# Two depthwise convolutions: first-conv taps on TensorE as 16 tiles of 32x32, second conv accumulated in PSUM, its products added on GpSimd

**Profile.** How to read it: one execution, slowest core, us unless ns; L and a number is a source line. 1 busy time by engine, 2 the same in 40 slices (tenths; PEclk the granted TensorE clock), 3 DMA queues, 4 the chain that set the end, 5 groups by cost and what they waited for, 6 DMA issues and landing times.

```text
span 568.4 us, 4497 instructions; the slowest of 8 cores (557.2 to 568.4 us)
## 1 busy us (share of the span) xinstructions
PE 471.3 (83%) x1450; PEld 274.4 (48%) x1450; DVE 542.9 (96%) x399; ACT 337.3 (59%) x383; POOL 230.5 (41%) x175
## 2 busy tenths in 40 slices
PE   0998697997989789888978979897996979949556
PEld 0765473654636355543635537363562636425222
DVE  5986899999999999999999999999999999999996
ACT  3747766477566747666835676557746655644212
POOL 2415242535525443542626334443643544332430
PEclk9999999898989998988997979999798988988978
DMA  8944765666856866776756757846653665573311
GB/s 176 333 143 78 139 121 106 142 155 147 210 124 148 189 143 154 154 168 155 160 135 149 161 139 174 192 111 138 137 132 74 134 148 125 121 163 86 111 74 74
DMA packets 23094, 81.35 MB, mean 143 GB/s; under 512 B 2832, under 2 KB 2848, under 8 KB 23072
## 3 DMA queue, kind: packets, MB, share of 16 engines
q0 software_dynamic: 12816, 46.67, 43.7%
q1 hardware_dynamic: 10256, 34.41, 18.0%
HBM read 17.63 MB, written 16.78 MB: 61 GB/s over the span
## 4 chain that ended last, share of the span: by engine, by line
DVE 69%; issue 20%; DMA 4%; PE 3%; ACT 2%; SPq 0%; ACTq 0%; DVEq 0%; POOLq 0%
DVE acc L743 37%; DVE acc L726 32%; PE acc L288 3%; DMA acc<-side 2%; DMA xring<-in_x 2%; PE prod L384 1%; ACT side L501 1%; SPq L225 0%; ACT edge L453 0%; ACT xhi L443 0%; ACT acc L488 0%; ACT acc L464 0%; ACT gain L524 0%; DVE xring L781 0%; PE prod L332 0%
## 5 line engine op out<-in xcount | busy, mean ns | idle before, releaser
L743 DVE SCALAR_TENSOR_TENSOR acc<-mix,prm,acc 128x1024 f32<-128x1024 f32 x167 | 307.2, 1846 | 4.8 <-DMA acc<-side 2.3
L726 DVE SCALAR_TENSOR_TENSOR acc<-xring,prm,acc 128x1008 f32<-128x1008 f32 (+2 forms) x193 | 238.8, 1260 | 12.5 <-PE acc L288 6.7
L817 POOL DMA_DIRECT2D acc<-side x89 | 81.6, 917 | 281.5 <-ACT side L501 246.2
L384 PE MATMUL prod<-acc,w_all 128*128 128x512 f32 x256 | 142.2, 709 | 57.0 <-ACT mix L477 43.1
L366 PE MATMUL prod<-edge,w1e 128*128 128x512 f32 x256 | 125.1, 607 | 13.6 <-ACT edge L453 13.5
L501 ACT ACTIVATE side<-mix,prm 128x1024 f32<-128x1024 f32 x89 | 100.4, 1140 | 47.9 <-DMA acc<-side 47.9
L384 PEld LDWEIGHTS prod<-acc,w_all 128*128 128x128 f32 x256 | 57.0, 229 | 139.7 <-issue 76.7
L453 ACT ACTIVATE edge<-acc,bn 128x1024 f32<-128x1024 f32 x32 | 38.4, 1201 | 117.0 <-DVE acc L726 117.0
L804 POOL TENSOR_TENSOR xlo<-xring,xhi 128x1088 fp32r<-128x1088 f32 (+1 forms) x32 | 80.9, 2527 | 19.5 <-ACT xhi L443 19.5
L832 POOL TENSOR_TENSOR xring<-xring,gain 128x1024 f32<-128x1024 f32 x30 | 80.2, 2673 | 16.6 <-ACT gain L515 16.6
L366 PEld LDWEIGHTS prod<-edge,w1e 128*128 128x128 f32 x256 | 48.9, 193 | 53.7 <-issue 27.8
(11 more groups left out here) (54 smaller groups left out, 249.0 us busy)
## 6 DMA issues: line engine op xcount, KB each, us to landing
acc<-side POOLq DMA_DIRECT2D x89, 512.0 KB, 4.9
xring<-in_x SPq DMA_DIRECT2D x32, 512.0 KB, 6.8
out<-xring SPq DMA_DIRECT2D x30, 512.0 KB, 3.2
out<-xring SPq DMA_DIRECT2D x4, 256.0 KB, 2.0
w1x<-in_w_t SPq DMA_DIRECT2D x1, 256.0 KB, 14.1
w1e<-in_w_t SPq DMA_DIRECT2D x1, 256.0 KB, 13.5
w_all<-in_w_t SPq DMA_DIRECT2D x1, 256.0 KB, 15.2
prm<-in_params SPq DMA_DIRECT2D x1, 32.0 KB, 1.8
```

Source lines behind the costliest of these rows:

```text
L384: mm = nc.tensor.matmul(prod[:, u, :], w2_all[:, cc, o * P:(o + 1) * P], acc2_of(k, cc)[:, half * HALF:(half + 1) * HALF], start=(cc == 0) ...
L726: nc.vector.scalar_tensor_tensor(out=acc, in0=x_rows(k, c, top + dy, rows, col + dx, cols), scalar=prm[:, at:at + 1], in1=acc, op0=ALU.mul ...
L743: nc.vector.scalar_tensor_tensor(out=acc, in0=mix_rows(k, c, tap), scalar=prm[:, at:at + 1], in1=acc, op0=ALU.mult, op1=ALU.add).then_inc( ...
L817: pool.dma_start(out=acc2_of(k, c), in_=side[:, c, :], accum_op=ALU.add).then_inc(sides_added[c], 16)
```

**Timings so far.**

| what | value |
|---|---|
| measured time, median of 3 (range) | 567.79 us (566.06 to 568.07) |
| span of the profiled execution, slowest core | 568.4 us |
| VectorE (DVE) busy | 542.9 us, 96%, 399 instructions |
| TensorE matmul (PE) busy | 471.3 us, 83%, 1450 |
| ScalarE (ACT) busy | 337.3 us, 59%, 383 |
| GpSimd (POOL) busy | 230.5 us, 41%, 175 |
| chain that ended last | DVE 69%, issue 20%, DMA 4%, PE 3% |
| spans of the cores | 557.2 to 568.4 us |
| granted TensorE clock, both dies | 0.933 and 0.927 |
| DMA bytes: accumulating queue, plain queue | 46.67 MB, 34.41 MB |

**Task.**

```python
edge = relu(bn(dwconv3x3(x, edge_w), ...))              # first conv, one 3x3 filter a channel
avg = mean(x, axis=(2, 3))
att = sigmoid(relu(avg @ fc1_w.T) @ fc2_w.T)            # a factor for each image and channel
fused = concatenate([x * att[:, :, None, None], edge], axis=1)
out = einsum('bchw,oc->bohw', fused, fusion_w) + fusion_b[...]
out = bn(out, ...)
out = dwconv3x3(out, deform_w)                          # second conv
out = einsum('bchw,oc->bohw', out, balance_w) + balance_b[...]
return bn(out, ...) * x
```

**Patch.**

- x is loaded a second time, as `xspread`: partition group j of 32 holds chunk j // 2, half j % 2 of the strip with a row above and below, and the four groups of 32 channels lie one after another along the free axis. TensorE is used as 16 tiles of 32x32: tile (j, m) multiplies channel group m of quad j by a 32x32 diagonal of taps, all in float32, unsplit. Four taps of both chunks are done so (all nine in strip 0); VectorE does the other five of both.
- x and its weights are no longer split; the fusion product is all float32, four matmuls a unit in place of eight.
- Second conv: ScalarE writes the centre to `total` and makes four products a chunk (three buffers; with the centre five), GpSimd adds these into `total`, and VectorE does four taps: the first reads `total` and writes `acc2` in PSUM, the last writes `y` in SBUF. The accumulating DMAs are gone.
- `acc2` takes two PSUM banks, so `prod` has two banks in place of four, used in turn by all groups of products. VectorE's second conv runs two strips behind (k-2), and `gain` is made in halves.
- The last two strips have fewer GpSimd adds: two a chunk, then one.

```diff
-SIDE_COUNTS = [(3, 3)] * (TOTAL - 2) + [(2, 1), (1, 1)]
-PE_COUNTS = [(0, 6), (3, 0)] + [(5, 0)] * (TOTAL - 2)
+QUAD = 32
+QUADS = P // QUAD
+HALO_ROWS = HALF_ROWS + 2
+PE_ORDER = [(0, 0), (0, 1), (1, 0), (-1, 0), (1, 1), (0, -1), (-1, -1), (-1, 1), (1, -1)]
+PE_COUNTS = [9] + [4] * (TOTAL - 1)
+SUM_ORDER = [(0, 0), (0, -1), (0, 1), (-1, 0), (-1, -1), (-1, 1)]
+SUM_COUNTS = [5] * (TOTAL - 2) + [3, 2]
+TURNS = [(2, 0), (2, 0), (2, 0), (2, 0), (1, 0), (2, 1), (1, 1), (2, 1), (1, 0), (2, 1), (1, 1), (2, 1)]
+TURNS += [(1, c) for _ in TAPS_3X3 for c in range(CHUNKS)]
+LAST_TURNS = [(2, c) for c in range(CHUNKS) for _ in TAPS_3X3]
+PRODUCTS = 3
...
+            def load_spread(k):
+                if not exists(k):
+                    return
+                if exists(k - 2):
+                    sp.wait_ge(acc1_begun, k - 1)
+                for j in range(QUADS):
+                    c, half = j // 2, j % 2
+                    top = (k % STRIPS) * ROWS + half * HALF_ROWS - 1
+                    skip, stop = int(top < 0), min(HALO_ROWS, HEIGHT - top)
+                    channels = x[k // STRIPS, c * P:(c + 1) * P, top + skip:top + stop, :]
+                    sp.dma_start(
+                        xspread[j * QUAD:(j + 1) * QUAD, k % 2, :, skip * WIDTH:stop * WIDTH],
+                        channels.rearrange("(m i) h w -> i m (h w)", i=QUAD)).then_inc(spread_loaded[k % 2], 16)
...
+            def conv(k):
+                if not exists(k):
+                    return
+                if k == 0:
+                    pe.wait_ge(diags_ready, 1)
+                pe.wait_ge(spread_loaded[k % 2], 16 * QUADS * (k // 2 + 1))
+                for c in range(CHUNKS):
+                    if exists(k - 1):
+                        pe.wait_ge(edge_ready[c], k)
+                taps = pe_taps(k)
+                for n, (dy, dx) in enumerate(taps):
+                    for m in range(QUADS):
+                        for j in range(QUADS):
+                            c, half = j // 2, j % 2
+                            top = int(first(k) and half == 0 and dy < 0)
+                            rows = HALF_ROWS - top - int(last(k) and half == 1 and dy > 0)
+                            col, cols = max(0, -dx), WIDTH - abs(dx)
+                            into = in_rows(acc1[m * QUAD:(m + 1) * QUAD, c, half * HALF:(half + 1) * HALF])
+                            of = in_rows(xspread[j * QUAD:(j + 1) * QUAD, k % 2, m, :])
+                            weight = diags[j * QUAD:(j + 1) * QUAD, m * 9 + TAPS_3X3.index((dy, dx)), :]
+                            mm = nc.tensor.matmul(
+                                into[:, top:top + rows, col:col + cols], weight,
+                                of[:, 1 + top + dy:1 + top + dy + rows, col + dx:col + dx + cols],
+                                start=(n == 0), stop=(n == len(taps) - 1))
+                mm.then_inc(acc1_begun, 1)
+
+            def bank(kind, k, u=0):
+                n = PLACE[kind, k, u]
+                if n >= 2:
+                    pe.wait_ge(group_taken, n - 1)
+                return prod[:, n % 2, :]
...
             def step(k):        # TensorE
+                if k:
+                    conv(k + 1)
+                w1(k, UNITS[0])
+                w1(k, UNITS[1])
+                w1(k, UNITS[2])
+                squeeze(k + 1)
+                w1(k, UNITS[3])
+                excite(k + 1)
+                for u in range(4):
+                    w2(k - 2, u)
...
             def step(k):        # ScalarE
+                if k:
+                    edge_out(k, 0)
+                    edge_out(k, 1)
+                gain_out(k - 3, 3)
+                begin_total(k - 1, 0)
+                for n in (1, 2):
+                    product_out(k - 1, 0, n)
+                sum_x(k + 4, 0)
+                mix_out(k, UNITS[0])
+                for n in (3, 4, 5):
+                    product_out(k - 1, 0, n)
+                begin_total(k - 1, 1)
+                mix_out(k, UNITS[1])
+                product_out(k - 1, 1, 1)
+                sum_x(k + 4, 1)
+                mix_out(k, UNITS[2])
+                hide(k + 1)
+                product_out(k - 1, 1, 2)
+                mix_out(k, UNITS[3])
+                attend(k + 1)
+                product_out(k - 1, 1, 3)
+                gain_out(k - 2, 0)
+                product_out(k - 1, 1, 4)
+                gain_out(k - 2, 1)
+                product_out(k - 1, 1, 5)
+                gain_out(k - 2, 2)
...
+            def conv2_op(k, c, n):      # VectorE
+                taps = dve_taps2(k)
+                tap = taps[n]
+                if n == 0:
+                    dve.wait_ge(total_begun[c], k + 1)
+                    if SUM_COUNTS[k] > 1:
+                        dve.wait_ge(product_added, adds(k, c) + SUM_COUNTS[k] - 1)
...
+                into = y[:, k % 2, c, :] if n == len(taps) - 1 else acc2[:]
+                before = total_of(k, c) if n == 0 else acc2[:]
                 nc.vector.scalar_tensor_tensor(
+                    out=in_rows(into), in0=mix_rows(k, c, tap), scalar=tap_of(2, tap, c), in1=in_rows(before),
+                    op0=ALU.mult, op1=ALU.add).then_inc(acc2_step[c], 1)
...
+            def add_product(k, c, n):   # GpSimd
+                if not (exists(k) and n < SUM_COUNTS[k]):
+                    return
+                at = adds(k, c) + n - 1
+                if n == 1:
+                    pool.wait_ge(total_begun[c], k + 1)
+                else:
+                    pool.wait_ge(product_added, at)
+                pool.wait_ge(product_ready, at + 1)
+                into = total_of(k, c)
+                nc.gpsimd.tensor_tensor(into, into, product[:, at % PRODUCTS, :], ALU.add).then_inc(product_added, 1)
...
             def step(k):        # GpSimd
+                for n in (1, 2):
+                    add_product(k - 1, 0, n)
+                times_x(k - 3, 0)
+                for n in (3, 4, 5):
+                    add_product(k - 1, 0, n)
                 times_x(k - 3, 1)
+                for n in (1, 2, 3, 4, 5):
+                    add_product(k - 1, 1, n)
```

More of the change, by code:

```diff
@@ L68, in dve_taps2 @@
[L68 to L79, removed]
@@ new lines, with exists, first, last @@
+TURNS += [(1, c) for _ in TAPS_3X3 for c in range(CHUNKS)]
+LAST_TURNS = [(2, c) for c in range(CHUNKS) for _ in TAPS_3X3]
+SETUP_STEPS = 11
+PRODUCTS = 3
+def exists(k):
+    return 0 <= k < TOTAL
+def first(k):
+    return k % STRIPS == 0
+def last(k):
+    return k % STRIPS == STRIPS - 1
+def pe_taps(k):
+    return PE_ORDER[:PE_COUNTS[k]]
+def dve_taps1(k):
+    return [t for t in TAPS_3X3 if t not in pe_taps(k)]
+def sum_taps(k):
+    return SUM_ORDER[:SUM_COUNTS[k]]
+def dve_taps2(k):
+    return [t for t in TAPS_3X3 if t not in sum_taps(k)]
@@ new lines, with groups_of_step, end_of @@
+UNITS = [0, 2, 1, 3]
+def groups_of_step(k):
+    of = [("w1", k, u) for u in UNITS] if exists(k) else []
+    if exists(k + 1) and first(k + 1):
+        of[3:3] = [("squeeze", k + 1, 0)]
+        of += [("excite", k + 1, 0)]
+    of += [("w2", k - 2, u) for u in range(4)] if exists(k - 2) else []
+    return of
+GROUPS = [("squeeze", 0, 0), ("excite", 0, 0)] + [g for k in range(TOTAL + 2) for g in groups_of_step(k)]
+PLACE = {g: n for n, g in enumerate(GROUPS)}
+def end_of(kind, k):
+    return max(PLACE[kind, k, u] for u in range(4)) + 1
@@ L86, in build, with taken, mix_done, adds @@
+def taken(kind, k, u=0):
+    return PLACE[kind, k, u] + 1
+def mix_done(k, c):
+    return max(taken("w1", k, 2 * c), taken("w1", k, 2 * c + 1))
+def adds(k, c):
+    return CHUNKS * sum(SUM_COUNTS[j] - 1 for j in range(k)) + c * (SUM_COUNTS[k] - 1)
 def build(nc: bass.Bass, x, params, w1_t, w2_t, fc1_t, fc2_t, out):
-    f32, f32r = mybir.dt.float32, mybir.dt.float32r
+    f32 = mybir.dt.float32
     ACT, ALU = mybir.ActivationFunctionType, mybir.AluOpType
@@ L183, in sides_before, with steps1, steps2 @@
[L183 to L188, removed]
         def loads(k):
             return 16 * (k // RING + 1)
[L193 to L197, removed]
+        def steps1(k):
+            return sum(len(dve_taps1(j)) for j in range(k))
+        def steps2(k):
+            return sum(len(dve_taps2(j)) for j in range(k))
@@ L199, in tap_of @@
         def tap_of(conv, tap, c):
             dy, dx = tap
[L201 to L206, removed]
+            at = TAPS + ((conv - 1) * 9 + (dy + 1) * 3 + dx + 1) * CHUNKS + c
+            return prm[:, at:at + 1]
@@ L228, in last_half @@
[L228 to L244, removed]
@@ new lines, in store, with store_last @@
+            def store(k, c):
+                sp.wait_ge(out_ready, 2 * k + c + 1)
+                i, at = k // STRIPS, (k % STRIPS) * SIZE
+                sp.dma_start(out_images[i, :, c, at:at + SIZE], x_flat(k, c)).then_inc(x_stored, 16)
+            def store_last(u):
+                sp.wait_ge(last_out_ready, u + 1)
```

(158 more changed lines are left out.)

535 lines of the change are left out of this document (149 added, 386 removed).

**Effect.** New time over old: 0.9115, so faster.

| | before | after |
|---|---|---|
| time, median of 4 runs (range) | 567.63 us (566.06 to 568.07) | 516.80 us (515.12 to 520.16) |
| ratio to before, 95% interval | | 0.9115 (0.9079 to 0.915) |
| span of the profiled execution | 568.4 us | 513.3 us |
| VectorE busy | 542.9 us, 96% | 391.6 us, 76% |
| TensorE busy | 471.3 us, 83% | 434.8 us, 85% |

The kernel is 8.8% faster.

A forecast was written before the change was run, and what follows sets the result against it. The prediction took VectorE, 96% busy, to bound the kernel before and GpSimd to set the step after. Fourteen steps of about 30.5 us, 427 us, plus 98 us for start and end gave 525 us, range 485 to 635.

The forecast's parts named there:

- the place of the second conv's sum: VectorE's second conv: two SBUF inputs let GpSimd block it, mean 1.85 us against 1.28 alone; afterwards only each chunk's first operation.
- saving of up to 11 us a strip: VectorE, per strip: 18 operations in 22.7 us when nothing blocks them, in place of 22 in 33.6 us.
- The tiles overlap: TensorE: if a tap's 16 tiles run at once, four taps add about 4 to 5 us, 26 us a strip.
- strongest way to the other side: TensorE: tiles don't overlap, 64 matmuls cost 28 us or more, 50 us a strip, about 800 us; no separate chance given.
- The step that failed: Each middle strip: GpSimd sets the step, about 30.5 us with waits; fourteen such steps are 427 us.
- The mis-sized term: GpSimd, per strip: eight adds and two products at 2.67 us, 26.7 us, about 29 us with two VectorE operations let in.
- the engines come out nearly level: Per strip after the change: VectorE 22.7 us, GpSimd about 29, TensorE 26, ScalarE about 21.
- The other term that missed: Outside the fourteen steps: 98 us, 43 for start and first step and 55 for the end.
- the second read of x: Loading x a second time: it comes new with the change and lies off the path; no size given.
- The weaker rival: GpSimd, nearly always busy, starves the two blocked VectorE operations: step of 38 us, 630 us; no separate chance given.

The follow-up runs named there:

- run 106: Not a run label: 106 counts operations. That run is the changed kernel with the second conv summed in SBUF again, 581.58 us in one run.

**Why the prediction was right in its sum, and where its steps missed.**

The prediction said 525 us, 485 to 635, and faster with 0.60. The kernel takes 516.8 us, 8.8% less than before. That the sum came within 8 us is partly luck: two errors of 31 and 43 us, told below, had opposite signs.

**What paid: the place of the second conv's sum.** The prediction read from the trace before that VectorE's second-conv operations, with both inputs in SBUF, stood still while GpSimd ran, and that only the first of each chunk would do so after. This is the main cause of the measured outcome. With the sum put back into SBUF, and nothing else undone, the kernel took 581.6 us in one run in place of 516.8, more than the 568.0 us of the kernel before beside it. In that run 106 operations went from 1.28 us to a mean of 2.3 us and GpSimd's adds from 2.47 to 3.00 us, while the first conv's, one input in PSUM, stayed at 1.25. The kernel before shows the same in its own trace: 167 such operations at a mean of 1.85 us, where one alone takes 1.28, are 95 us of standing still; after the change 32 operations at 2.17 us are 29 us.

What this shows is that the rest of the change gains nothing without the sum in PSUM. It doesn't show that the sum in PSUM alone would have given the 51 us: the kernel before with only that moved was not run, and the 65 us hold with GpSimd's 118 adds in the kernel, which it did not have before. Nor was the unsplit x tried by itself. It took 61.1 us of rounding work off GpSimd, and some of TensorE's: the x half of the fusion product was 176.5 us of matmuls before and is 121.0 us after.

The Trainium skill, SBUF — State Buffer, section "SBUF: two separate sides", states that VectorE with two SBUF inputs and GpSimd take a shared pair of ports by an exclusive lock, held for the whole instruction. The traces agree in kind: in the run with the sum in SBUF one operation of each came every 3.31 us. In size they are a little kinder: alone the two take 1.28 and about 2.36 us, 3.64 in a row.

**Fewer VectorE operations: a small part.** The prediction's saving of up to 11 us a strip had both reasons, fewer operations and operations that don't stand still, in one number. The 15 steps between the first and the last `edge` took 27.4 us each in place of 32.5, 5 us less. With one tile tap in place of four, VectorE had 378 conv operations, more than the 360 of before, and the kernel still took 530.9 us beside 566.2, one run of each. The three taps that TensorE took over are thus worth about 14 us with the sum in PSUM, though they spare VectorE 85 us of busy time (391.6 against 477.0 us): TensorE, not VectorE, sets the step of the changed kernel.

**The tiles overlap.** The prediction's strongest way to the other side was that they would not, with about 800 us. Sixty-four float32 tile matmuls take 4.44 us a strip, 1.11 us a tap, against 0.86 us for one float32 matmul of the whole array; the prediction had 4 to 5 us. Its price for the other case was too low by its own numbers: 64 matmuls of two passes at 0.45 us are 57.6 us, and not 28, a step of 79 us and not 50. It depends on the order of the instructions: with the taps innermost, so that consecutive matmuls go to one tile, the same 64 took 54 to 58 us and the kernel 1,461.6 us. The Trainium skill, TensorE: Matmul & The Clock Gate, section "Measured speedup vs the span model", gives 10.6 times for 16 tiles of 32x32; no run here has that comparison; the two orders, in float32 and both at a granted clock of 1.00, differ by 57.87 / 4.44 = 13 times.

**The step that failed: who sets the step.** The prediction had GpSimd set it, at 30.5 us. It is TensorE, which the prediction had at 26 us and so behind GpSimd: 26.67 us in the middle of the kernel, 25.2 us of matmuls without a gap and 1.44 us in which it waits for `edge`. Three runs show it. GpSimd's adds at half their width left the step at 26.67 us. A fifth tap on TensorE, which takes two operations from VectorE, made the step 1.05 us longer and the kernel 14.7 us slower. `edge` moved ahead of a `gain` half on ScalarE took the wait away and gave 12.8 us, 504.0 us in all. The mis-sized term is GpSimd's: the prediction took 2.67 us, the mean length of one operation, for the distance of two. Records of consecutive operations overlap; in the changed kernel two adds in a row take 4.8 us, and ten operations need 24 us, not 26.7. The trace before held this: an operation of 2.68 us began at 272.25 and the next at 274.60, 2.35 us later. The step from 29 us for GpSimd to 30.5 "with waits" had no row behind it. That the engines come out nearly level was right: in two middle steps of 26.67 us TensorE was busy 25.2 us, GpSimd 23.5 and 25.5, VectorE 22.1 and 23.4, ScalarE 20.5.

**The other term that missed: start and end.** The prediction gave them 98 us, 43 up to the second step and 55 behind the last. They took 68.4 us (the tiles of strip 2 begin there) and 60.6 us, 129 in all, while the 14 steps between took 384 us and not 427. The two errors, +31 and -43 us, nearly cancel, which is why the sum came out near the time. The prediction called the second read of x off the path; at the start it is on it. The tiles of strip 0 wait for that copy until 21.6 us, and their nine taps end only at 40.8 us. Before the change `edge` of strip 0 began at 22.5 us.

**The weaker rival: GpSimd starving VectorE.** It did not come, though GpSimd was busy 220 of the 240 us from 160 to 400. VectorE's longest blocked operation was 3.30 us, against 8.23 us before; even with the whole sum in SBUF it was 3.40 us. What differs is that each add waits for a semaphore of the one before it, which leaves a moment between them; that this is the reason is argued, not tried.

**What to carry to other kernels.**

When VectorE and GpSimd work side by side, look at where each VectorE operation's inputs lie before counting operations: here an operation with one input in PSUM cost 1.28 us and the same with both in SBUF 2.3 us, and 106 of them decided between 8.8% faster and, in one run, 2.4% slower. After a large cut to the busiest engine, count the next one's queue by the distance of its instructions, not by their mean lengths, and look at the last wait in its loop: one activation moved in ScalarE's order was worth another 12.8 us. Write the loop over small matmuls so that consecutive instructions go to different tiles: here that was 4.4 us, and with four in a row to one tile 54 to 58 us.

**What the runs showed of the hardware that I had not expected.**

- A float32 tile matmul is two records, and I had feared that they would follow each other and hold up the next tile. In the interleaved order 128 records of 0.58 to 0.61 us took 4.44 us in the middle of the kernel, 35 ns apiece. In the order with one tile at a time it was 0.42 to 0.46 us apiece, and it mattered little whether the granted clock was 0.50 (54.3 us for the 128 of a strip in the middle) or 1.00 (189.7 us for the 13 taps, 416 passes, of the first two strips). The interleaved order did not hold its pace everywhere: the tiles of strip 1 took 6.42 us in place of 4.44, at a granted clock of 0.66.
- In the run with one tile at a time the granted clock was 1.00 up to 271 us, with 248 us of such tile matmuls behind it. From 292 to 350 us and from 700 to 753 us, again with such matmuls alone, it was 0.50. What made it fall there and not earlier is open. Windows of that run (busy us of PE, PEld, DVE, ACT and POOL with their records, granted clock, DMA share, GB/s):

```profile
150.00:205.00 55.00, 55.00 (x86) 12.27 (x83) 0.00 (x0) 0.00 (x0) 0.00 (x0) 1.00 0.00 0
...
740.00:753.00 13.00, 13.00 (x30) 2.91 (x27) 0.00 (x0) 0.00 (x0) 0.00 (x0) 0.50 0.01 1
...
760.00:778.00 18.00, 17.14 (x40) 7.23 (x39) 16.38 (x13) 15.22 (x18) 15.71 (x7) 1.00 0.29 69
```

  TensorE counts as busy throughout the first two windows, and had the higher of its two levels, 2.4 GHz, in the first and the lower, 1.2 GHz, in the second; in the third, behind some 6 us of full-array matmuls, it had 2.4 GHz again. With all 16 tiles in turn the clock was 1.00 from 100 to 340 us and 0.97 from 340 to 400.
- An accumulation in SBUF beside GpSimd slows both engines: the adds of GpSimd took 3.00 us in place of 2.47.
